# The first attention phase: running sums of outer products, or masked score tiles with a state per tile

**Profile.** The page is one execution under the profiler, slowest core; times in us unless marked ns, Lnnn a source line. Parts: engine busy times, 40 slices in busy tenths (PEclk is TensorE's granted clock), DMA queues, the critical chain, the costliest instruction groups (busy, mean ns, idle before and its releaser), DMA issues. The chain is left out here.

```text
span 2515.1 us, 45359 instructions
## 1 busy us (share of the span) xinstructions
PE 2115.4 (84%) x14145; PEld 1053.8 (42%) x14145; DVE 1877.9 (75%) x3156; ACT 1462.4 (58%) x3107; POOL 1390.6 (55%) x1268
## 2 busy tenths in 40 slices
PE   5778788599999999999999999964889898999648
PEld 2444444144444444444444444432444444444233
DVE  4878878378787877887787787755888787887273
ACT  3444443266666666676666667630777676777521
POOL 6899898355555666555566555413444444444320
PEclk8889899599999999999999999985999999999968
DMA  2000000000000000000000000001112121121062
GB/s 79 1 0 0 0 0 1 14 1 1 0 0 0 0 0 0 0 0 0 0 0 0 0 0 1 1 4 54 55 57 59 48 66 49 56 59 45 14 241 85
DMA packets 67522, 62.21 MB, mean 25 GB/s; under 512 B 8576, under 2 KB 58880, under 8 KB 67360
## 3 DMA queue, kind: packets, MB, share of 16 engines
q1 hardware_dynamic: 66208, 59.42, 7.8%
q10 hardware_dynamic: 1152, 0.79, 0.1%
HBM read 42.62 MB, written 17.56 MB: 24 GB/s over the span
## 5 line engine op out<-in xcount | busy, mean ns | idle before, releaser
L678 POOL TENSOR_TENSOR b_vprod<-b_xvg,b_wv 128x2560 f32<-128x2560 f32 x62 | 277.7, 4479 | 449.3 <-DVE b_wv L933 446.8
L1607 DVE TENSOR_REDUCE c_nmax<-banks 128x2 f32<-128x1024 f32 (+3 forms) x512 | 403.6, 817 | 120.5 <-PE banks L1484 111.6
L725 ACT ACTIVATE b_probT<-banks 128x512 f32<-128x512 f32 x512 | 305.8, 598 | 321.3 <-PE banks L814 320.9
L904 DVE TENSOR_REDUCE b_nmax<-banks 128x2 f32<-128x1024 f32 x256 | 312.2, 1220 | 191.9 <-PE banks L804 186.6
L1329 POOL TENSOR_SCALAR_AFFINE_SELECT c_ex<-c_ex 128x256 f32<-128x256 f32 x512 | 201.8, 406 | 328.5 <-ACT c_ex L1397 216.9
L714 ACT ACTIVATE b_prob<-banks,b_nmax 128x512 f32<-128x512 f32 x512 | 352.1, 688 | 17.6 <-DVE b_nmax L904 16.0
L814 PEld LDWEIGHTS banks<-ident,b_prob 128*128 128x128 f32 x2048 | 228.7, 141 | 261.7 <-issue 185.1
L1397 ACT ACTIVATE c_ex<-banks 128x512 f32<-128x512 f32 x512 | 277.4, 595 | 85.0 <-PE banks L1499 81.9
L814 PE MATMUL banks<-ident,b_prob 128*128 128x128 f32 x2048 | 312.6, 280 | 7.3 <-ACT b_prob L714 1.0
L825 PE MATMUL banks<-b_probT,b_v 128*64 128x512 f32 x1024 | 275.5, 616 | 29.3 <-issue 19.8
L804 PE MATMUL banks<-b_k,b_q 64*128 64x512 f32 x1024 | 291.5, 647 | 3.5 <-ACT b_prob L714 2.8
(11 more groups left out here) (231 smaller groups left out, 3835.9 us busy)
## 6 DMA issues: line engine op xcount, KB each, us to landing
d_w<-in_L_ffn_w SPq DMA_DIRECT2D x16, 1024.0 KB, 14.2
c_stack<-c_parts SPq DMA_DIRECT2D x192, 64.0 KB, 1.9
c_k<-c_stack SPq DMA_DIRECT2D x128, 96.0 KB
c_q<-c_stack SPq DMA_DIRECT2D x64, 96.0 KB
x<-in_L_attn_x SPq DMA_DIRECT2D x16, 256.0 KB, 2.8
out<-x SPq DMA_DIRECT2D x16, 256.0 KB, 3.3
c_q<-c_shifts SPq DMA_DIRECT2D x64, 12.0 KB
c_shifts<-c_cparts SPq DMA_DIRECT2D x32, 24.0 KB
```

Source lines behind the costliest of these rows:

```text
L678: own.only(nc.gpsimd.tensor_tensor(vprod[:, :, :, :], xvg[:, i, 0:VC].rearrange("p (a e k) -> p a e k", a=1, e=E).to_broadcast([P, H, E, DH]),
L725: nc.scalar.activation(probT[:, hh, i, :], PS[:, TURN + hh, :], ACT.Copy).then_inc(turned_taken, 1)
L904: nc.vector.tensor_reduce(nmax[:, pr % 2, i, :], PS[:, 2 * (i % 2):2 * (i % 2) + 2, :], AX.X, ALU.max, negate=True).then_inc(max_ready, 1)
L1607: last = nc.vector.tensor_reduce(nmax[:, hf, t, hh:hh + 2], PS[:, buf:buf + 2, c0:c0 + (t + 1) * P], AX.X, ALU.max, negate=True)
```

**Timings so far.**

- median of 3 runs: 2524.68 us (2524.16 to 2525.61)
- profiled execution: its own time, its span: 2516.86 us, 2515.1 us
- granted TensorE clock, whole span: 0.938 of full speed
- busy in the span: TensorE, DVE, ACT, POOL: 84%, 75%, 58%, 55%

**Task.**

```python
def _kernel(x, gamma, beta):
    xn = (x - x.mean(-1)) / (std(x, ddof=1) + 1e-06)
    return square(gamma * xn + beta)
q, k, v = split(layernorm(x) @ Wqkv + bqkv, 3)      # 512 x 128 each
kerq, kerk = _kernel(q, gamma_q, beta_q), _kernel(k, gamma_k, beta_k)
# per head: f, g = 0..7
kv  = cumsum(einsum('tf,tg->tfg', kerk, v), over t)
out = einsum('tf,tfg->tg', kerq, kv)
Z   = 1 / (einsum('tf,tf->t', kerq, cumsum(kerk)) + 1e-06)
x   = x + (out * Z) @ Wo + bo
```

**Patch.** The phase no longer forms running sums for each token. For a tile of 128 tokens it computes the products of all queries with all keys in each head (four groups of four heads, one PSUM bank of 512 columns each); DVE multiplies each bank by a triangular matrix and writes it to SBUF, and TensorE multiplies that by the values and a one. What earlier tiles contribute comes from a state, the summed outer products of the tiles before, which TensorE forms by matmuls of turned key features with values and which DVE masks to each head's own block. The query features are spread to four copies by ACT, each with only the heads of one group position left in, so that one matmul on 32 rows serves four heads. The means of q and k are taken out of the weights, the bias rides on a constant channel, and gamma, beta and the square are applied by ACT after a transpose. Projections, features, state, sums, transposes and the output share three PSUM banks in a fixed ring of uses (`SLOTS`); four banks hold the scores, one holds the products with the values. The steps are written out instead of looped, and one more runs ahead.

```diff
-        def outer_product(b, i, par, first):
...
-        def tile_sums(b, i, par, first):
...
-        def carry(b, i):
...
-        def use_cum(own, b, i, par):
...
+GH = 4
+NG = H // GH
+VW = 32
+PAIR = 256
+AVB, SMALL, N_SMALL = 4, 5, 3
...
+    STEPS = range(-4, B + 1)
+    SLOTS = ((("qkv0", 2), ("qkv1", 2), ("sums1", -1)),
+             (("qkv2", 2), ("qkv3", 2), ("kerk", 0)),
+             (("qT", 1), ("kT", 1), ("state", 0), ("turn", -1)),
+             (("xnT", 3), ("out", -1), ("sums0", 0)))
+    uses = [(name, n + d) for n in STEPS for slot in SLOTS for name, d in slot if 0 <= n + d < B]
+    number = {use: u for u, use in enumerate(uses)}
...
+        def scale(b, hf):
+            if hf == 0:
+                pool.wait_ge(qk_r, b + 1)
+                if b > 0:
+                    filled(pool, "kT", b - 1)
+            i = slice(2 * hf, 2 * hf + 2)
+            nc.gpsimd.tensor_tensor(qkn[:, i, :, :].rearrange("p i a n -> p (i a) n"),
+                                    qk[:, b % 2, i, :, :].rearrange("p i a n -> p (i a) n"),
+                                    qr[:, i, :].rearrange("p i (a n) -> p (i a) n", n=1).to_broadcast([P, 4, C]),
+                                    ALU.mult).then_inc(qk_scaled, 1)
...
+        for n in STEPS:
+            if within(n + 1):
+                scale(n + 1, 0)
+            if within(n + 1):
+                scale(n + 1, 1)
+            if within(n + 3):
+                if n == -3:
+                    pool.wait_ge(w_loaded, 16 * N_LOADS)
+                add_bias(n + 3)
+            if within(n + 2):
+                qk_std_of(n + 2)
+            if within(n + 4):
+                shift_of(n + 4)
...
+        def take_qkv(b, i):
+            name = f"qkv{i}"
+            filled(act, name, b)
+            if b == 0 and i == 0:
+                act.wait_ge(v_cleared, 2)
+            bank = bank_of(name, b)
+            nc.scalar.activation(qk[:, b % 2, i, :, :].rearrange("p a n -> p (a n)"), bank[:, 0:2 * C], ACT.Copy)
+            is_taken(nc.scalar.activation(v[:, b % 3, i, :, 0:D], bank[:, 2 * C:3 * C].rearrange("p (h g) -> p h g", h=H),
+                                          ACT.Copy), name, b)
+        def features(b, a):
+            name, dst = (("qT", qT), ("kT", kT))[a]
+            filled(act, name, b)
+            is_taken(nc.scalar.activation(dst[:, b % 2, :], bank_of(name, b), ACT.Square, bias=beta[:, a:a + 1],
+                                          scale=gamma[:, a:a + 1]), name, b)
+        def spread(b, a):
+            if a == 0:
+                taken(act, "qT", b)
+            nc.scalar.activation(q4[:, b % 2, :, a, :], qT[:, b % 2, :].rearrange("p (i n) -> p i n", n=P), ACT.Identity,
+                                 bias=zero[:, 0:1], scale=place[:, a:a + 1]).then_inc(q4_ready, 1)
+        def take_av(b, i):
+            act.wait_ge(in_av, b * T + i + 1)
+            nc.scalar.activation(oT[:, i, :], PS[:, AVB, :], ACT.Copy).then_inc(oT_ready, 1)
...
+        for n in STEPS:
+            if within(n - 1):
+                take_av(n - 1, 3)
+            if within(n + 2):
+                take_qkv(n + 2, 0)
+                take_qkv(n + 2, 1)
+            if within(n + 3):
+                normalise(n + 3, 0)
+            if within(n):
+                take_av(n, 0)
+            if within(n + 2):
+                take_qkv(n + 2, 2)
+                take_qkv(n + 2, 3)
+            if within(n):
+                take_kerk(n)
+            if within(n + 3):
+                normalise(n + 3, 1)
+            if within(n):
+                take_av(n, 1)
+            if within(n + 1):
+                if n == -1:
+                    act.wait_ge(w_loaded, 16 * N_LOADS)
+                    act.wait_ge(place_ready, 1)
+                features(n + 1, 0)
+                features(n + 1, 1)
+                spread(n + 1, 0)
+            if within(n - 1):
+                take_turn(n - 1)
+            if within(n + 1):
+                spread(n + 1, 1)
+            if within(n):
+                take_av(n, 2)
+            if within(n + 3):
+                take_xnT(n + 3)
+            if within(n + 1):
+                spread(n + 1, 2)
+                spread(n + 1, 3)
...
+        def scores(b, i):
+            at = b * T + i
             if i == 0:
+                taken(pe, "kT", b)
+                pe.wait_ge(q4_ready, b * GH + GH)
+            if at > 0:
+                pe.wait_ge(dve_masked, at * NG)
+            for g in range(NG):
+                rows = slice(g * VW, (g + 1) * VW)
+                last = nc.tensor.matmul(PS[:, g, :], kT[rows, b % 2, i * P:(i + 1) * P],
+                                        q4[rows, b % 2, i, :, :].rearrange("p a n -> p (a n)"), start=True, stop=True)
+            last.then_inc(in_scores, 1)
+        def values(b, i):
+            at = b * T + i
+            pe.wait_ge(dve_masked, (at + 1) * NG)
+            if at > 0:
+                pe.wait_ge(oT_ready, at)
+            for g in range(NG):
+                for a in range(GH):
+                    last = nc.tensor.matmul(PS[a * VW:(a + 1) * VW, AVB, g * P:(g + 1) * P], v[:, b % 3, i, g * GH + a, :],
+                                            sm[:, at % 2, g, a, :], start=True, stop=True, skip_group_check=True)
+            last.then_inc(in_av, 1)
...
+            elif name in ("qT", "kT"):
+                pe.wait_ge(qk_scaled, 2 * b + 2)
+                for i in range(T):
+                    last = nc.tensor.transpose(bank[:, i * P:(i + 1) * P], qkn[:, i, ("qT", "kT").index(name), :], ident[:, :])
+            elif name == "kerk":
+                for i in range(T - 1):
+                    last = nc.tensor.transpose(bank[:, i * P:(i + 1) * P], kT[:, b % 2, i * P:(i + 1) * P], ident[:, :])
+            elif name == "state":
+                taken(pe, "kerk", b)
+                for c in range(T - 1):
+                    for i in range(c + 1):
+                        last = nc.tensor.matmul(bank[:, c * H * G:(c + 1) * H * G], kerk[:, i, :], v[:, b % 3, i, :, 0:G],
+                                                start=(i == 0), stop=(i == c), skip_group_check=True)
+            elif name[:4] == "sums":
+                hf = int(name[4])
+                if hf == 0:
+                    taken(pe, "state", b)
+                pe.wait_ge(oT_ready, b * T + 2 * hf + 2)
+                for i in range(2 * hf, 2 * hf + 2):
+                    c0 = (i % 2) * PAIR
+                    if i > 0:
+                        nc.tensor.matmul(bank[:, c0:c0 + H * G], qT[:, b % 2, i * P:(i + 1) * P], state[:, i - 1, :],
+                                         start=True, stop=False, skip_group_check=True)
+                    for g in range(NG):
+                        last = nc.tensor.matmul(bank[:, c0 + g * GH * G:c0 + (g + 1) * GH * G], oT[:, i, g * P:(g + 1) * P],
+                                                sel[:, :, :].rearrange("p a n -> p (a n)"), start=(i == 0), stop=True,
+                                                skip_group_check=True)
...
+        for n in STEPS:
+            for at, slot in enumerate(SLOTS):
+                if within(n):
+                    scores(n, at)
+                if at == 0 and within(n - 1):
+                    values(n - 1, T - 1)
+                if at > 0 and within(n):
+                    values(n, at - 1)
+                for name, d in slot:
+                    if within(n + d):
+                        use(name, n + d)
...
+        def mask(b, i):
+            at = b * T + i
+            dve.wait_ge(in_scores, at + 1)
+            if at >= 2:
+                dve.wait_ge(in_av, at - 1)
+            for g in range(NG):
+                nc.vector.tensor_tensor(sm[:, at % 2, g, :, :], PS[:, g, :].rearrange("p (a n) -> p a n", n=P),
+                                        tri[:, :].rearrange("p (a n) -> p a n", a=1).to_broadcast([P, GH, P]),
+                                        ALU.mult).then_inc(dve_masked, 1)
+        def take_state(b):
+            filled(dve, "state", b)
+            is_taken(nc.vector.tensor_tensor(
+                state[:, :, :], bank_of("state", b)[:, 0:(T - 1) * H * G].rearrange("p (c n) -> p c n", c=T - 1),
+                own_head[:, :, :].rearrange("p (a h) g -> p a (h g)", a=1).to_broadcast([P, T - 1, H * G]),
+                ALU.mult), "state", b)
...
+        def divide(b, hf):
+            name = f"sums{hf}"
+            filled(dve, name, b)
+            sums = bank_of(name, b).rearrange("p (i n) -> p i n", n=PAIR)[:, :, 0:H * G].rearrange(
+                "p i (h g) -> p i h g", g=G)
+            own.only(nc.vector.tensor_scalar(zeps[:, :, :], sums[:, :, :, D], 1e-6, None, ALU.add))
             own.only(nc.vector.reciprocal(rz[:, :, :], zeps[:, :, :]))
+            if b > 0 and hf == 0:
+                filled(dve, "turn", b - 1)
+            is_taken(nc.vector.tensor_tensor(
```

(251 more changed lines are left out.)

199 lines of the change are left out of this document (23 added, 176 removed).

**Predicted.** The prediction took TensorE and DVE to bound the first phase after the change: sixteen sequences of 24 us make 384 us, with some 35 us filling and draining about 419 instead of 453.7 us, so 34 us less, 2490 us (range 2452 to 2532).

**Outcome.** Change in run time: -2.6%.

| | before | after |
|---|---|---|
| median of 4 runs each | 2524.42 us (2519.68 to 2525.61) | 2457.68 us (2454.93 to 2460.14) |
| ratio, 95% interval | | 0.9739 (0.9722 to 0.9756) |
| profiled execution: its time, its span | 2516.86, 2515.1 us | 2457.39, 2455.4 us |
| first phase (to the second's first load) | 453.7 us | 380.2 us |
| second, third, fourth phase | 1236.3, 696.1, 129.0 us | 1238.2, 708.5, 128.5 us |

The change makes the kernel 66.7 us faster. In the two traces, whose spans differ by 59.7 us, the first phase is 73.4 us shorter (453.65 less 380.22), and the third, whose code did not change, 12.4 us longer.

What follows compares the result with a forecast made beforehand.

Steps and rivals of the forecast that it cites:

- The main cause: First phase: with POOL under 10 us a sequence, the bound moves to TensorE and DVE; 24 us a sequence instead of 26.6.
- a ring: First phase before the change: no engine full, engines wait for each other in a circle, one sequence every 26.6 us.
- TensorE's work: First phase: TensorE has about 21 us of work a sequence after the change.
- The scores: First phase, TensorE: matmuls on 32 rows overlap four deep, 1.1 us a tile, 4.5 us a sequence.
- The values: First phase, TensorE: 32 narrow instructions a tile at 50 ns each, 1.6 us, 6.4 us a sequence.
- all the rest: First phase, TensorE: projections, transposes, state, sums and output, estimated at 10 us.
- The term that was mis-sized: First phase: 3 us a sequence added for waiting on four score banks and three small banks.
- The 24 us a sequence: First phase: predicted time for each sequence, with 3 us of waiting included; sixteen make 384 us.
- DVE's work: First phase: 16 maskings at 11.0 us, with statistics, divisions and additions that stay, 20 us a sequence.
- One masking: First phase, DVE: 128x512 from PSUM, priced at 0.69 us from an addition of that shape; 16 a sequence, 11.0 us.
- Filling and draining: First phase: costs some 35 us, more than the 28 before, since four steps run ahead.
- The other side: First phase: small banks and single score-bank set put masking and matmuls in series, 28 us a sequence, 2555 us; slower 0.21.

**Why the prediction was right, and where it was off.**

The prediction had the first phase at 419 us and the time at 2490 us; the phase took 380.2 us. The measured 2457.68 us lie near the lower end of the range (2452 to 2532), and the gain of 66.7 us is about twice the 34 us forecast. The direction and the engine were right, and the size was off, mostly by a waiting time that did not come. The time was missed by 32 us and the phase by 39, since part of the phase's gain does not show in the time.

- **The main cause, right.** The first phase is now set by TensorE's own program. A sequence takes 21.52 us, of which TensorE is busy 94.7%, 20.4 us, at full granted clock; before, a sequence took 26.6 us with no engine full. Three runs show it: a swap in DVE's order that took a wait of 1.05 us a sequence from TensorE made the phase 17.1 us shorter (16 times 1.05 is 16.8), 1.47 us a sequence of its matmuls left out made it 22.0 us shorter (16 times 1.47 is 23.5), and 2.5 us a sequence of masking added to DVE, on top of the first of these, made it 9.1 us longer, not 40.
- **What bound the kernel before, right.** It was said that the engines wait for each other around a ring. With 9.3 us a sequence of POOL's work left out of the kernel before, its first phase went from 453.7 to 424.6 us; with half of DVE's reduction left out too, to 403.0 us. Each showed only in part (1.8 of 9.3 us, 1.35 of 2.4 us a sequence), as is to be expected where engines wait for each other. The two together took 50.7 us from that phase, but they are no parts of the change, which took 73.4 us. How its gain splits among the work taken from POOL and DVE, the steps written out, the extra step ahead and the higher granted clock was not measured.
- **TensorE's work, right in the sum, by luck in its terms.** 21 us a sequence were estimated, 20.4 measured. The scores came as estimated: on 32 rows a tile's 8 instructions of 512 columns take 1.07 us from start to the start of what follows, 134 ns each, 4.3 us a sequence (4.5 estimated), where 64 rows take 283 ns. The Trainium skill, "TensorEngine Tiling (Array Packing)", section Theoretical Speedup, gives up to fourfold for 32 rows and up to twofold for 64; the trace agrees, as on 128 rows two such instructions of the second phase take 0.96 to 1.06 us, 480 to 530 ns each. The values take 1.01 us a tile in the same way, 4.0 us a sequence, where 6.4 were estimated; that leaves 12.1 us for all the rest, where 10 were estimated without rows. These two errors cancel. The sum said nothing of the clock either: TensorE's 20.4 us were measured at a granted clock of 1.00, while the first phase before had 0.91 (200 to 300 us). That it would be full was taken for granted.
- **The term that was mis-sized: waiting.** 3 us a sequence were added for the single set of score banks and the three small banks in turn. Measured were 1.05 us, nearly all at one place, the bank that DVE freed after a masking when it could have freed it before. The score banks cost almost nothing: while DVE masks a tile for 2.48 us, TensorE has the values of the tile before and three or four small uses to do, so in 250 us the maskings waited 50.7 us for scores and the scores 1.1 us for maskings. The 24 us a sequence should have been 21.5: 1.95 us of the difference are this waiting and 0.6 us TensorE's work. Sixteen times 2.5 is 40 us, the miss of the phase (419 against 380.2 us).
- **DVE's work, too high.** 20 us a sequence were estimated, 77.95% of 21.52 us, 16.8 us, measured. One masking was priced by the mean of a single operation, 0.69 us; four back to back take 2.48 us, 0.62 us each. That is 1.1 of the 3.2 us; the rest lies in the work that was estimated without rows. It did not matter, since DVE has slack: of 40 us of masking added, 31 did not show.
- **Filling and draining, right.** 35 us estimated, 35.9 measured.
- **The other side** (small banks and masking in series, 28 us a sequence, 2555 us) did not come: scores and masking of a tile take 3.7 us in series, and with the work that TensorE has in between, the next tile's scores start 5.1 to 5.8 us after these began.
- **Part of the gain did not arrive.** The phase is 73.4 us shorter in the traces, the median of the runs 66.7 us. The third phase, unchanged in code, took 696.1 to 704.1 us in four profiles with the old first phase and its variants and 698.3 to 710.8 in four with the new one. The unchanged kernel alone differed by 5.4 us there between two executions, so a cost of the change in that phase is not shown. What sets the two groups apart are TensorE's stops of some 3 us, which end on nothing that the profile shows: none to two with the old first phase, two to four with the new one. Less these stops the phase takes 692.9 to 700.8 and 692.0 to 699.3 us. The Trainium skill, "Runtime: NRT & Kernel Launch", section Instruction fetch mechanics, says that a taken branch to code outside the window being fetched stops an engine until it has come; no run here shows whether that is what they are.

**What to carry to other kernels.**

When several engines are busy 75 to 90% and none is full, price a change by the engine that will be full after it, and add only the waits that can be named: for each shared buffer, put what its next user does in the meantime beside the time that its reader holds it. Where a wait ends on a buffer whose reader sat idle shortly before, try a swap of program order; here one such swap, of a division and a masking on DVE, brought 2457.7 down to 2439.0 us. Slack is read anew after each change: after that swap hardly any was left behind one of the maskings.

**What the runs showed of the hardware.**

- Here a narrow float32 matmul took as long as its weight load. The sums' matmuls with 36 moving columns took 45.6 us for 372 instructions, 123 ns each, while their weight loads were busy 45.5 us; 96 instructions of the output with 128 columns took 12.9 us, 134 ns each. In the changed kernel these narrow matmuls are 45.6 of the 250 us (100 to 350 us), about a fifth of TensorE's time, for a few columns.
- With 32 columns of weights the 32 instructions of a tile's values took 1.08 us, 34 ns each, where 50 ns had been estimated from another phase.
- TensorE's granted clock, between 200 and 300 us, was 0.91 before and 1.00 after. Its longest wait in that stretch was 4.0 us before (for the copies of the running sums) and 1.1 us after.
